# Turning the first cross-attention's probabilities in three pieces of mixed heads, through two shared PSUM banks

**Trace summary.** One profiled execution on the slowest core, in us unless ns is written; L12 is line 12 of the kernel. 1 busy time (PEld: TensorE's weight loads), 2 busy tenths in 40 slices (PEclk: granted clock), 3 DMA queues, 4 the chain that ended last, 5 costly groups with the idle time before them and its releaser, 6 DMA issues. The chain is left out here.

```text
span 381.3 us, 8399 instructions
## 1 busy us (share of the span) xinstructions
PE 347.4 (91%) x3132; PEld 270.5 (71%) x3132; DVE 273.2 (72%) x607; ACT 183.2 (48%) x476; POOL 151.2 (40%) x169
## 2 busy tenths in 40 slices
PE   8999799979999999999999999978998899989960
PEld 4686477765878756788788778864654699979960
DVE  4856889958645748988989988867758756555632
ACT  2451377731750047989989898951111223323210
POOL 5303999982000127951250000005031557676640
PEclk9999999989999989999999999999999999999995
DMA  7400000000000026560000000009710111111105
GB/s 218 169 3 0 2 2 2 2 2 2 1 0 2 2 52 150 133 155 12 2 2 3 2 2 3 2 14 364 286 57 1 36 28 50 51 44 43 48 29 165
DMA packets 10391, 20.35 MB, mean 53 GB/s; under 512 B 2192, under 2 KB 4752, under 8 KB 10224
## 3 DMA queue, kind: packets, MB, share of 16 engines
q1 hardware_dynamic: 7776, 15.08, 13.1%
q0 software_dynamic: 1616, 3.54, 3.0%
q10 hardware_dynamic: 960, 1.20, 0.9%
HBM read 12.54 MB, written 2.56 MB: 40 GB/s over the span
## 5 line engine op out<-in xcount | busy, mean ns | idle before, releaser
L554 ACT ACTIVATE probT<-ps,snm 128x512 f32<-128x512 f32 (+3 forms) x128 | 66.2, 528 | 10.2 <-DVE snm L863 9.9
L368 POOL TENSOR_SCALAR vare<-mv 128x4 f32<-128x4 f32 x12 | 2.8, 230 | 134.4 <-DVE mv L626 134.4
L1301 PE MATMUL ps<-khead,reps 96*128 96x368 f32 (+4 forms) x224 | 50.9, 326 | 1.9 <-ACT probT L554 0.2
L863 DVE TENSOR_REDUCE snm<-ps 128x2 f32<-128x512 f32 (+2 forms) x64 | 51.2, 821 | 1.7
L1056 PE MATMUL ps<-steady 128*128 128x512 bf16 x193 | 47.1, 393 | 1.3 <-POOL steady L364 1.3
L1301 PEld LDWEIGHTS ps<-khead,reps 96*128 96x128 f32 x224 | 38.1, 195 | 10.6 <-ACT probT L554 5.7
L1322 PE MATMUL ps<-cst,probT 128*128 128x128 f32 x320 | 44.3, 276 | 1.0 <-DVE probT L873 0.4
L1440 PE MATMUL ps<-xgT,wt 128*128 128x128 f32 x368 | 44.9, 275 | 0.0
L1440 PEld LDWEIGHTS ps<-xgT,wt 128*128 128x128 f32 x368 | 42.9, 192 | 0.0
L439 POOL TENSOR_TENSOR khead<-kreps,cst 96x512 fp32r<-96x512 f32 x30 | 30.3, 1035 | 31.7 <-PE ps L1301 22.6
L487 ACT ACTIVATE xnT<-ps 128x512 f32<-128x512 f32 x12 | 7.1, 597 | 69.3 <-PE ps L1064 69.3
(11 more groups left out here) (244 smaller groups left out, 682.3 us busy)
## 6 DMA issues: line engine op xcount, KB each, us to landing
wall<-in_fgu SPq DMA_DIRECT2D x8, 512.0 KB, 7.8
reps<-qhigh SPq DMA_DIRECT2D x16, 128.0 KB, 2.3
wall<-in_fdn SPq DMA_DIRECT2D x8, 256.0 KB, 8.1
w<-in_w SPq DMA_DIRECT2D x1, 1024.0 KB, 8.5
kreps<-xnTh SPq DMA_DIRECT2D x16, 64.0 KB, 2.0
reps<-qlow SPq DMA_DIRECT2D x8, 128.0 KB, 2.3
cst<-in_cst SPq DMA_DIRECT2D x1, 553.0 KB, 6.5
wts<-in_wts SPq DMA_DIRECT2D x1, 520.0 KB, 7.3
```

The lines of the kernel that those rows point to most:

```text
L554: last = act.activation(sprob[:, par, j, at:at + w], ps[:, 2 * par + j, at:at + w], ACT.Exp, bias=snm[:, par, m + j:m + j + 1], accum_out= ...
L863: last = dve.tensor_reduce(snm[:, par, m:m + 2], two[:, :, at:at + w], AX.X, ALU.max, negate=True)
L1301: return pe.matmul(dst[:, to:to + k1 - k0], reps[:, b, pair // 2, v, c * P:(c + 1) * P], khead[:, i_, k0:k1], **flags)
```

**Old kernel.**

| | before |
|---|---|
| time, median of 3 runs | 383.94 us |
| the profiled execution's own time / its span | 383.34 us / 381.3 us |
| mean granted TensorE clock | 0.979 of full |
| PE, DVE, ACT, POOL busy, share of the span | 91%, 72%, 48%, 40% |
| stage of the change (first scores to last output copy) | 38.97 to 84.36 us |
| DVE maximum of a step (128 x 1386 elements) | 1.59 us |
| 48.0 to 76.4 us: PE, DVE, ACT, POOL busy | 27.24, 26.78, 20.34, 26.00 of 28.4 us |

**Task.**

```python
def _L0_xattn_ref(query, key, value, Wq, bq, Wk, bk, Wv, bv, Wo, bo):
    q = (query @ Wq.T + bq).reshape(b, tq, 16, 8).transpose(0, 2, 1, 3)
    k = (key @ Wk.T + bk).reshape(b, tk, 16, 8).transpose(0, 2, 1, 3)
    v = (value @ Wv.T + bv).reshape(b, tk, 16, 8).transpose(0, 2, 1, 3)
    scores = jnp.einsum('bhqd,bhkd->bhqk', q, k) / np.sqrt(8)
    attn = jax.nn.softmax(scores, axis=-1)
    out = jnp.einsum('bhqk,bhkd->bhqd', attn, v)
    return out.transpose(0, 2, 1, 3).reshape(b, tq, 128) @ Wo.T + bo

x = x + _L0_attn_ref(_layernorm(x), ...)
x = x + _L0_xattn_ref(_layernorm(x), ctx_1024, ctx_1024, ...)
x = x + _L0_ffn_ref(_layernorm(x), ...)      # and three more layers
```

**Modification.**

- The probabilities of four heads (308 columns) are turned as three pieces of 128, 128 and 52 columns that mix heads, in place of four pieces of 77. The value matrices are laid out to match (`cvx`, `cvp`, masked by `whose`), from a repeated context `ctxR`, a new load; POOL adds the bias and masks them.
- Turned pieces and the values' results go by turns through two banks, bank 3 of each b. The next scores of a b wait only for its subtraction, and are issued ahead of the turns.
- Maximum and subtraction cover 16 heads, each in two instructions. The sums of all but the last steps are cut from 77 to 20 terms a head by POOL, and DVE sums those.
- The output copy goes from DVE to ACT. POOL's table work is split: weights and 4 of 17 table steps ahead of the stage, the rest behind it.

```diff
-HS, HPB = 18, 6
+HPB = 6
+KCHUNKS = (P, P, QH * TK - 2 * P)
+NK = len(KCHUNKS)
+STEPS0 = B * NC
...
+        ctxR = sb("ctxR", [P, B, NK * P])
...
-        ckb = sb("ckb", [P, B, HPB, TK])
-        cvp = sb("cvp", [TK, B, H, QC])
-        cmax = sb("cmax", [P, B, HS])
-        shifted = prob[:, :, 0:3, :].rearrange("p b c t -> p b (c t)")[:, :, 0:HS * TK]
+        ckb = sb("ckb", [P, B, QH, TK])
+        cvp = sb("cvp", [P, B, NK, H // QH, QC])
+        cvx = sb("cvx", [P, B, NK, D])
+        cmax = sb("cmax", [P, B, H])
+        shifted = prob[:, :, 0:3, :].rearrange("p b c t -> p b (c t)")[:, :, 0:H * TK]
         cprob = shifted
-        cprobT = probT[0:TK, :, :, :]
...
+        pair_sums = hid[:, :, 0:2, :].rearrange("p b e t -> p b (e t)")[:, :, 0:H * 38].rearrange("p b (h k) -> p b h k", k=38)
+        quad_sums = hid[:, :, 2, 0:H * 20].rearrange("p b (h k) -> p b h k", k=20)
...
+        def turn_bank(u):
+
+            return bank(u % 2, 3)
+
+        def step_of(c, b):
+            return B * c + b
+
+        def turn_unit(n, t):
+
+            return 4 * n + t
+
+        def value_unit(n):
+
+            return min(4 * n + 7, 4 * STEPS0 + 1)
+
+        def upto(u):
+
+            return B + u + (u < 4) - (u > 4 * STEPS0)
...
+            sp.dma_start(ctxR[:, :, :], d["ctxR"]).then_inc(d_wr, 16)
...
+            def near_step(k):
+
+                link(pool.tensor_scalar(hit[:, :], C["dist"], float(k), R["rel"][:, k:k + 1], ALU.is_equal, ALU.mult))
+                link(pool.tensor_tensor(near[:, :], near[:, :], hit[:, :], ALU.add))
+
             if stages > 1:
-                for b in both:
-                    rstds(1, b)
-                pool.wait_ge(d_r, 16 * 2)
-                for b in both:
-                    pool.wait_ge(xn_ready[b], 2 * NC)
-                for b in both:
-                    add_bias(1, b, "cbo")
-
                 pool.wait_ge(d_w12, 16 * 2)
                 pool.tensor_copy(b2h[:, :], b2[:, :])
                 link(pool.tensor_copy(w1h[:, :, :], w12[:, 0]))
                 pool.tensor_tensor(b2l[:, :], b2[:, :], b2h[:, :].bitcast(F32), ALU.subtract)
                 pool.tensor_tensor(w1l[:, :, :], w12[:, 0], w1h[:, :, :].bitcast(F32),
                                    ALU.subtract).then_inc(w12_split, 1)
+                pool.wait_ge(d_r, 16 * 2)
+                link(pool.tensor_scalar(near[:, :], C["dist"], -1.0, None, ALU.is_equal))
+                for k in range(NEAR_FIRST):
+                    near_step(k)
+                for b in both:
+                    rstds(1, b)
+                for b in both:
+                    pool.wait_ge(c_pt, b + 1)
+                    link(pool.tensor_tensor(cvx[:, b], cvx[:, b], R["cbv"].unsqueeze(1).broadcast_to([P, NK, D]), ALU.add))
+                    pool.tensor_tensor(cvp[:, b], cvx[:, b].rearrange("p t (g q) -> p t g q", q=QC),
+                                       C["whose"].rearrange("p (t q) -> p t q", q=QC).unsqueeze(2).broadcast_to([P, NK, H // QH, QC]),
+                                       ALU.mult).then_inc(consts, 1)
+                for b in both:
+                    pool.wait_ge(xn_ready[b], 2 * NC)
+                for b in both:
+                    add_bias(1, b, "cbo")
+
+                def part_sums(c, b):
+                    probs = cprob[:, b].rearrange("p (h k) -> p h k", k=TK)
+                    pool.wait_ge(c_e[b], c + 1)
+                    if c:
+                        pool.wait_ge(c_sum[b], c)
+                    link(pool.tensor_tensor(pair_sums[:, b], probs[:, :, 0:38], probs[:, :, 38:76], ALU.add))
+                    pool.tensor_copy(quad_sums[:, b, :, 19:20], probs[:, :, 76:77])
+                    pool.tensor_tensor(quad_sums[:, b, :, 0:19], pair_sums[:, b, :, 0:19], pair_sums[:, b, :, 19:38],
+                                       ALU.add).then_inc(c_half, 1)
+
+                for c in range(NC - 1):
+                    for b in both:
+                        part_sums(c, b)
...
                 pool.memset(svp[:, :, :, :, :], 0.0).then_inc(v_ones, 1)
                 pool.tensor_copy(maskb[:, 0:NEAR2], C["mask"]).then_inc(mask_ready, 1)
                 pool.tensor_copy(identb, ident).then_inc(mask_ready, 1)
-                dist = C["dist"]
-                link(pool.tensor_scalar(near[:, :], dist, -1.0, None, ALU.is_equal))
-                for k in range(CLIP + 1):
-                    link(pool.tensor_scalar(hit[:, :], dist, float(k), R["rel"][:, k:k + 1], ALU.is_equal, ALU.mult))
-                    last = pool.tensor_tensor(near[:, :], near[:, :], hit[:, :], ALU.add)
-                    if k < CLIP:
-                        link(last)
-                link(last)
+                for k in range(NEAR_FIRST, CLIP + 1):
+                    near_step(k)
...
+                    act.wait_ge(c_t, b + 1)
+                    act.activation(cvx[:, b].rearrange("p t d -> p (t d)"), turn_bank(b)[:, 0:NK * D], ACT.Copy).then_inc(c_pt, 1)
+                def outputs(n):
+                    c, b = divmod(n, B)
+                    act.wait_ge(c_t, upto(value_unit(n)))
+                    act.activation(oacc[:, b, c * P:(c + 1) * P], turn_bank(value_unit(n))[:, 0:P], ACT.Copy).then_inc(c_pt, 1)
+
                 for c in range(NC):
                     for b in both:
                         act.wait_ge(c_sub[b], c + 1)
                         act.activation(cprob[:, b], shifted[:, b], ACT.Exp).then_inc(c_e[b], 1)
-                        for u in range(NC):
-                            act.wait_ge(c_t[b], NC * c + u + 1)
-                            act.activation(cprobT[:, b, u], bank(b, TBANK[u])[0:TK, :], ACT.Copy).then_inc(c_pt[b], 1)
+                        n = step_of(c, b)
+                        for t, w in enumerate(KCHUNKS):
+                            u = turn_unit(n, t)
+                            act.wait_ge(c_t, upto(u))
+                            act.activation(probT[0:w, b, t], turn_bank(u)[0:w, :], ACT.Copy).then_inc(c_pt, 1)
+                        if n:
+                            outputs(n - 1)
+                outputs(STEPS0 - 1)
...
             dve.wait_ge(d_r, 16 * 2)
-            dve.wait_ge(consts, 3)
+            dve.wait_ge(consts, 1)
             for b in both:
                 dve.wait_ge(k_ps[b], after("k_ps"))
                 dve.tensor_scalar(ckT[:, b], bank(b, 3)[:, 0:TK], cols[:, 1:2], None, ALU.add)
-                for j in range(QH):
-                    def slot(v):
-                        return v.rearrange("p (g j e) -> p g j e", j=QH, e=HD)[:, :, j]
-                    dve.tensor_tensor(cvp[:, b].rearrange("p (g j) q -> p g j q", j=QH)[:, :, j, j * HD:(j + 1) * HD],
-                                      slot(bank(b, 3)[0:TK, 128:256]), slot(R["cbv"][0:TK, :]), ALU.add)
...
                 def shift(c, b):
-                    s3 = ps[:, NC * b:NC * b + 3, 0:HPB * TK].rearrange("p a (h k) -> p a h k", k=TK)
-                    m3 = cmax[:, b].rearrange("p (a h) -> p a h", h=HPB)
                     dve.wait_ge(c_s[b], 3 * (c + 1))
-                    link(dve.tensor_reduce(m3, s3, AX.X, ALU.max))
-                    dve.tensor_tensor(shifted[:, b].rearrange("p (a h k) -> p a h k", h=HPB, k=TK), s3,
-                                      m3.unsqueeze(3).broadcast_to([P, 3, HPB, TK]), ALU.subtract).then_inc(c_sub[b], 1)
+                    pieces = []
+                    for a0, n, heads_ in ((0, 2, HPB), (2, 1, QH)):
+                        at = HPB * a0
+                        pieces.append((ps[:, NC * b + a0:NC * b + a0 + n, 0:heads_ * TK].rearrange("p a (h k) -> p a h k", k=TK),
+                                       cmax[:, b, at:at + n * heads_].rearrange("p (a h) -> p a h", h=heads_),
+                                       shifted[:, b, at * TK:(at + n * heads_) * TK].rearrange("p (a h k) -> p a h k", h=heads_, k=TK)))
+                    for s_, m_, _ in pieces:
+                        last = dve.tensor_reduce(m_, s_, AX.X, ALU.max)
+                    link(last)
+                    if c:
+                        dve.wait_ge(c_t, upto(turn_unit(step_of(c - 1, b), NK - 1)))
+                        dve.wait_ge(c_half, step_of(c - 1, b) + 1)
+                    for s_, m_, to in pieces:
+                        last = dve.tensor_tensor(to, s_, m_.unsqueeze(3).broadcast_to(list(s_.shape)), ALU.subtract)
+                    last.then_inc(c_sub[b], 1)
 
                 def sums(c, b):
-                    dve.wait_ge(c_e[b], c + 1)
-                    dve.tensor_reduce(rz[:, b, c], cprob[:, b, 0:H * TK].rearrange("p (h k) -> p h k", k=TK), AX.X, ALU.add)\
-                        .then_inc(c_sum[b], 1)
-
-                def outputs(c, b):
-                    dve.wait_ge(c_o[b], c + 1)
-                    dve.tensor_copy(oacc[:, b, c * P:(c + 1) * P], bank(b, 3)[:, c * P:(c + 1) * P]).then_inc(c_on[b], 1)
+                    if c + 1 < NC:
+                        dve.wait_ge(c_half, step_of(c, b) + 1)
```

(130 more changed lines are left out.)

**After the run.** Run time went up by 1.4%.

The changed kernel takes 388.79 us (median of 20 runs, 385.75 to 392.78), the kernel before 383.94 us (20 runs). The ratio is 1.0136, 95% interval 1.0106 to 1.0165: slower by 1.4%, 4.9 us between the medians. The profiled execution took 390.44 us, its span is 388.6 us against 381.3, and its mean granted TensorE clock 0.954 against 0.979. Medians here are over all runs of a kernel, while each ratio uses only runs within 1.5% of the fastest of the same kernel.

The account below looks back on a forecast made before the run. The prediction took the loop through PE and ACT, not DVE, to bound the changed attention stage. Savings of 1.5 us in steps, 2.3 in filling and 1.2 at the end made 5 us: 378.9 us, range 375.5 to 382.2.

Parts of the forecast that it names:

- POOL's moved work: Table work ahead of the second norm's roots: about 13.5 us, fits by some 2 us; later part ends before wanted.
- The step of 4.4 us: First cross-attention: PE and ACT loop closes at about 4.4 us against 4.68, saving 1.5 us over five steps.
- DVE's saved 1.3 us: First cross-attention: DVE needs about 3.4 us a step, stops being the bound; most of its 1.3 us is not collected.
- The filling: Start of the first cross-attention: shorter by about 2.3 us, next scores not waiting for copies and DVE lighter.
- The end of the stage: End of the first cross-attention, clock 0.78: a quarter fewer turns and values, sums done meanwhile, save about 1.2 us.
- The other side: First cross-attention: shared banks and output copy stretch steps to about 5 us, POOL's roots late; 387 us, no separate chance.

Follow-up runs that it names:

- both edits: Changed kernel with POOL's clear moved ahead of the third norm's reciprocal roots and six fill matmuls in each of the last two steps: 380.46 us, ratio 0.9945.

**Why the prediction was wrong.**

**The main cause: POOL's clear of the padded value tile was moved onto DVE's third normalisation.** The prediction expected 378.9 us and got 388.79. It judged POOL's moved work by its deadline alone and gave it no price: ahead of the second norm it fits, and behind the third it still ends before it is wanted. Both hold (the early part ended at 29.2 us, the roots were asked for at 30.3), and neither is what mattered. The clear is the first thing that POOL does after giving DVE the reciprocal roots that the normalisation waits for, and in the three traces with the clear in this place it starts 0.09 to 0.10 us before DVE's second four normalisations. These took 4.17 us in place of 1.12. PE waited 3.00 us; its granted clock over the stretch was 0.67, that is, partly at 1.2 GHz, and the gate's matmuls took 3.42 us in place of 1.85. The stretch from norm to gate grew from 5.5 to 10.9 us. Moved alone in the kernel before, the clear gave 388.04 us, a ratio of 1.0152 (1.0087 to 1.0217). Moved ahead of the roots in the changed kernel, it left a ratio of 1.0025 (0.9974 to 1.0075). So the clear alone costs as much as the whole measured slowdown; what is left without it, a gain in the steps and losses in clock and beside the table work, comes out near nothing.

In the kernel before, the same clear ran for the same 3.51 us, from 43.51 us, beside DVE's maximum and subtraction from PSUM, and these took their usual 1.59 and 1.60 us. So it is not POOL's work as such that holds DVE, but which DVE operation meets it: the normalisation goes from SBUF to SBUF with one tensor input. Reading SBUF is not enough: with the clear moved ahead of the roots, DVE's sum of 1232 elements from SBUF took its usual 1.44 us beside it.

```profile
43.51 3.51 POOL L412 MEMSET svp<- 128x4096 f32 x1
43.76 1.59 DVE L713 TENSOR_REDUCE cmax<-ps 128x18 f32<-128x1386 f32 x1
...
45.39 1.60 DVE L714 TENSOR_TENSOR prob<-ps,cmax 128x1386 f32<-128x1386 f32 x1
```

The Trainium skill, "SBUF — State Buffer", section "SBUF: two separate sides", says of the port pair that DVE and GpSimd share that it is an exclusive lock, taken for the whole instruction by whichever starts first, where DVE runs in a 2-port mode or has two SBUF inputs against a GpSimd op that reads SBUF. The trace agrees with a wait for the whole instruction: one of the four normalisations took 3507 ns where the median is 342. By that rule it must have run in a 2-port mode, as it has one SBUF tensor input; no row here shows the mode.

**The step of 4.4 us was right.** It was worked out as a loop of exponential (1.22), turns and copies, a wait for the shared bank, values and the output copy on ACT, and measured 4.41 against 4.68. Over the five steps behind the third exponential, at full clock, that is 1.39 us, for the 1.5 expected (22.03 us in the kernel with both edits, 23.42 in the old one with the clear moved). In the changed kernel's own trace four of the five were that short, and the last took 5.49 us. That DVE's saved 1.3 us would mostly not be collected was right too.

**The filling gave nothing.** The prediction had the third exponential 2.3 us earlier, as the next scores no longer wait for the copies. It began at 52.51 us against 53.02, but the first scores had begun at 38.53 against 38.97: from first scores to third exponential it is 13.98 us against 14.05, so 0.07 us for the 2.3. The second exponential had to wait on ACT for the three copies of the first step, whose third piece waits for its bank, and began at 47.31 us; and in the second step the second turn waited 0.69 us for the first one's copy, because its wait is counted for an output copy that otherwise comes ahead of the first turn's copy, and in the second step that output copy does not exist yet.

**The end of the stage went the other way in this trace.** The prediction took a quarter fewer turns and values, with sums done meanwhile, for 1.2 us. From the start of the last exponential to the turning of the outputs it was 10.98 us against 9.14. The last two steps have no next scores, so PE idled 1.5 us before each of their turns, and the clock was 0.73 from 70 to 76 us and 0.51 up to 86.6; the old stage's end ran at 0.80 from 77 to 85.6 us in its own profile. With six plain matmuls in each of these gaps the whole stretch ran at full clock and that distance was 7.23 us. The old stage's end, seen at full clock in the run with only the clear moved, takes 7.47 us, so the shorter work by itself is worth 0.24 us up to there and 0.52 us up to the third norm. With both edits the kernel took 380.46 us, ratio 0.9945 (0.9908 to 0.9983), against 385.17 without the fill. Without the clear's edit, the fill gave 387.4 us, which can't be told from 388.79 by medians.

At full clock in both, the new stage takes 49.78 us from its first scores to the third norm, the old one 51.76: 1.98 us less, where the prediction had 5. So without the clear and the clock it would still have been two and a half times too much, mostly by the filling. Part of the 0.9945 may be the fill's own: the fill was not tried in the kernel before.

**The other side was named by other causes.** The prediction's case for 387 us was a step of 5 us and POOL late for the second norm's roots. The step was 4.41 us, and POOL was 1.1 us early. That the measured time lies near 387 is chance.

**The table steps beside the routing were not foreseen.** They are 1.2 and 0.76 us each, and a routing comparison of DVE with two SBUF inputs took 1.15 us in place of 0.69 beside one. With them left out on top of both edits, the kernel took 379.43 us, ratio 0.9869 (0.9836 to 0.9902): 2.9 us less by the ratios, but only 0.6 us from the third to the fourth norm in the traces. Their exact price stays open, also because they were not tried in another place.

**What to carry to other kernels.**

When work of POOL is moved off one stage, read what DVE does in the place where it lands, not only whether it ends in time. In these traces a long clear was harmless beside DVE's maximum and subtraction from PSUM and beside its sums; placed right behind a small result that a normalisation from SBUF to SBUF waits for, it started first each time and held it for its whole length. And where a pipeline's last steps lose part of PE's work, look at the granted clock there: with the clear out of the way, plain matmuls in the gaps were worth 3.1 us by the ratios and 4.7 by the medians, more than five steps shortened by 0.27 us each.

**What the runs showed of the hardware.**

- A clear of 128x4096 elements on POOL (3.52 us) held one DVE normalisation of 128x128 for 3507 ns in place of 342, and left DVE's PSUM maximum and subtraction at 1.59 and 1.60 us and its sum of 128x1232 from SBUF at 1.44 us.
- POOL is held as well: a table operation that takes 1.20 us took up to 2.03 us beside DVE's routing comparisons.
- TensorE's granted clock fell in the burst behind an idle piece of only 1.5 us: four turns there took 1.03 us in place of 0.62. It doesn't fall each time: in the old kernel with the clear moved, PE idled 1.70 us at the same point of the stage and the clock stayed at 1.00.
